# A graph network kernel on one core: tiles 4 to 15 of the count stage unrolled with two pairs of batches per window, one tile per loop turn, and ScalarE's row scaling in other portions

**Trace summary.** How to read it: one execution, slowest core, us unless ns; L and a number is a source line. 1 busy time by engine, 2 the same in 40 slices (tenths; PEclk the granted TensorE clock), 3 DMA queues, 4 the chain that set the end, 5 groups by cost and what they waited for, 6 DMA issues and landing times.

```text
span 8184.9 us, 162175 instructions
## 1 busy us (share of the span) xinstructions
PE 5648.1 (69%) x37232; PEld 4322.8 (53%) x37233; DVE 4565.1 (56%) x15998; ACT 3651.2 (45%) x11389; POOL 3173.8 (39%) x3146
## 2 busy tenths in 40 slices
PE   2566666666556666666666666666664499999999
PEld 1223333344344444444444444444443499999999
DVE  5776666666666666666666666666662322222222
ACT  3123333444667767676766666666651000000000
POOL 4113333433556666666666666666530000000000
PEclk5556566666778888888888888888885599999999
DMA  2001111111222232222222222222220299999998
GB/s 70 26 23 43 43 43 60 46 62 60 69 84 87 87 96 92 86 87 85 87 85 85 86 86 85 85 85 85 84 74 18 87 381 381 382 366 387 386 384 347
DMA packets 268152, 1083.18 MB, mean 132 GB/s; under 512 B 152902, under 2 KB 153926, under 8 KB 204102
## 3 DMA queue, kind: packets, MB, share of 16 engines
q1 hardware_dynamic: 152502, 968.66, 30.5%
q0 software_dynamic: 100352, 102.96, 7.0%
q10 hardware_dynamic: 14902, 8.11, 0.4%
HBM read 751.67 MB, written 327.81 MB: 132 GB/s over the span
## 4 chain that ended last, share of the span: by engine, by line
PE 44%; ACT 18%; issue 13%; DVEq 12%; DVE 11%; DMA 1%; ACTq 0%; SPq 0%
PE pw L832 19%; ACT rE L514 13%; PE pw L708 12%; PE pw L721 5%; PE pw L679 5%; ACT rB L544 4%; DVE rE L1094 3%; DVEq L1091 3%; DVEq L1134 3%; DVEq L1183 2%; DVE rE L1103 1%; PE pw L803 1%; DVE rE L1091 1%; DVE rA L1086 1%; DVEq L1094 1%
## 5 line engine op out<-in xcount | busy, mean ns | idle before, releaser
L470 POOL DMA_INDIRECT rE<-in_x,idx x3136 | 3171.7, 1011 | 2850.9 <-issue 968.8
L514 ACT ACTIVATE rE<-rE,cols 128x64 f32<-128x64 f32 x9408 | 2330.9, 338 | 9.5 <-DMA tab<-tab_d 9.5
L544 ACT CAST rB<-pw 128x792 bf16<-128x792 f32 x1568 | 1241.9, 813 | 2445.6 <-PE pw L721 1281.0
L708 PE MATMUL pw<-rE 128*128 128x193 f32 x7824 | 1832.6, 400 | 642.0 <-DVE rA L1086 632.8
L708 PEld LDWEIGHTS pw<-rE 128*128 128x128 f32 x7824 | 1708.2, 242 | 788.7 <-DVE rE L1155 687.8
L721 PE MATMUL pw<-rE 128*128 128x396 f16 x5120 | 1113.6, 351 | 749.7 <-ACT rB L544 619.4
L1103 DVE TENSOR_SCALAR rE<-iperm,gr 128x392 f16<-128x392 f16 x5120 | 1409.5, 316 | 1.2
L679 PE MATMUL pw<-rE 128*128 x2448 | 889.1, 466 | 638.8 <-DVE rE L1094 612.0
L721 PEld LDWEIGHTS pw<-rE 128*128 128x128 f16 x5120 | 458.2, 101 | 1301.6 <-ACT rB L544 878.9
L1091 DVE TENSOR_TENSOR rE<-iota,locol 128x256 f16 x1224 | 428.4, 350 | 1012.7 <-issue 449.0
L1094 DVE TENSOR_SCALAR rE<-iperm,gcol,wbase 128x392 f16 x2384 | 819.1, 385 | 5.0 <-issue 1.2
(11 more groups left out here) (224 smaller groups left out, 2088.1 us busy)
## 6 DMA issues: line engine op xcount, KB each, us to landing
rA<-count SPq DMA_DIRECT2D x392, 1568.0 KB, 8.4
count<-rB SPq DMA_DIRECT2D x98, 3136.0 KB, 10.0
rE<-in_x,idx POOLq DMA_INDIRECT x3136, 2.5
cols<-cols_d SPq DMA_DIRECT2D x98, 64.0 KB
cols_d<-rA SPq DMA_DIRECT2D x3, 1568.0 KB, 6.8
rA<-in_edge_attr ACTq DMA_DIRECT2D x1, 4608.0 KB
out<-gcol ACTq DMA_DIRECT2D x97, 32.0 KB, 5.8
rE<-in_x SPq DMA_DIRECT2D x24, 128.0 KB, 2.2
```

Of the source, the lines that this page charges most:

```text
L470: pool.indirect_dma_start(out=gath[:, s, u * CB + b, :], out_offset=None, in_=x, in_offset=bass.IndirectOffsetOnAxis(ap=idx[:, s, u * CB + ...
L514: ins = act.activation(wgath[:, u % 2, b, k * D:(k + 1) * D], gath[:, s, bb, :], ACT.Copy, scale=cols[:, s, 1 + k, bb:bb + 1])
L544: act.copy(stage[:, s, :, j * 2 * W:(j + 1) * 2 * W].rearrange("p h (w n) -> p w h n", w=2), pw[j % 2][:, :, 0:CW].rearrange("p w (h n) -> ...
L708: ins = pe.matmul(sums[:, 0:AW], onehot[:, bb, :], wgath[:, u % 2, bb, :], start=(bb == 0), stop=(bb == CB - 1))
```

**Timings so far.**

| | before |
|---|---|
| median of 3 runs | 8174.2 us |
| profiled execution: own time | 8186.71 us |
| profiled execution: span | 8184.9 us |
| mean granted clock of TensorE | 0.791 |
| busy: TensorE / weight load | 69% / 53% |
| busy: VectorE / ScalarE / GpSimd | 56% / 45% / 39% |
| chain that ended last, by engine | TensorE 44%, ScalarE 18%, issue 13%, VectorE's queue 12%, VectorE 11% |

**Reference program.**

```python
src, dst = ...                     # 400000 edges, sorted by dst; 12500 nodes
dst = (12500 * uniform ** 2.0)     # low node numbers get many more edges than high ones
# layer 0: Gaussian mixture convolution with 3 kernels
gauss = exp(sum(-0.5 * (attr - mu)**2 / (eps + sigma**2)))
msg = einsum('eko,ek->eo', (x[src] @ g).reshape(E, 3, 64), gauss)
aggr = segment_sum(msg, dst) / max(cnt, 1)
x = layernorm(x + silu(aggr + x @ root_w + bias + x))
# layer 1: two SAGE convolutions over the same edges
h = relu(x @ W_self1 + mean_over_edges(x[src], dst) @ W_neigh1 + b1)
x = layernorm(x + h @ W_self2 + mean_over_edges(h[src], dst) @ W_neigh2 + b2)
```

**Change tried.** Tiles 0 to 3 keep the loops over pairs. Tiles 4 to 15 run straight-line code with two pairs (four batches) per window, tiles 16 to 97 with one; the host-free tables get places for the wider range. VectorE's and TensorE's loops hold one tile per turn where they held two, so the buffer's slot is computed from t in a register, and VectorE loads all of a tile's table words at once. In the loop at a tile's end the next entry is loaded after the pairs have been issued, and the first entry comes with the tile's words. ScalarE scales 4, 2 and 2 of a chunk's batches (before the first, second and third cast) where it scaled 6 and 2.

```diff
-DT = 18
+DT = 4
+T4 = 16
 L = 40
-LP = L + 2
+LP = 2 * L + 4
...
             def load_cols(t, s):
-                sp.dma_start(cols[:, s], ...).then_inc(a_col[s], 16)
-                sp.dma_start(tab[0:1, s, :], tab_d[bass.ds(t, 1), :]).then_inc(a_col[s], 16)
+                sp.wait_ge(a_col, t * 32 + 1)
+                sp.sem_inc(s_tick[4], 1)
+                sp.dma_start(cols[:, s], ...).then_inc(a_col, 16)
+                sp.dma_start(tab[0:1, s * TW_:(s + 1) * TW_], tab_d[bass.ds(t, 1), :]).then_inc(a_col, 16)
...
                 if not last:
+                    sp.wait_ge(a_list, t + (base + 1))
+                    sp.sem_inc(s_tick[4], 1)
                     load_cols(t + (base + 2), s)
...
                     if ahead:
                         for v in range(2):
                             rows(s2, u2, v)
-                    if ahead:
-                        rows(s2, u2, 2)
                     for jj in range(4):
                         j = 4 * u + jj
-                        if ahead and jj == 1:
-                            rows(s2, u2, 3)
+                        if ahead and 1 <= jj <= 2:
+                            rows(s2, u2, jj + 1)
                         act.wait_ge(a_used, 2 * NU * i + (s * NU + j + RU + 1))
                         act.copy(stage[...], pw[j % 2][...]).then_inc(a_evac, 1)
...
-            def unit(t, n):
+            def unit(t, n, pairs_w):
                 g = t * NU + (n + 1)
                 pe.wait_ge(a_evac, g)
                 pe.wait_ge(a_pair, g)
                 for w in range(2):
-                    for b in range(2):
-                        r = 2 * (n % RU) + w
-                        ins = pe.matmul(pw[n % 2][:, w, 0:CW], lo1h[:, r, :, b], comp[:, r, b, :],
-                                        start=(b == 0), stop=(b == 1))
+                    for p in range(pairs_w):
+                        r = ((2 * n + w) * pairs_w + p) % (2 * RU)
+                        for b in range(2):
+                            ins = pe.matmul(pw[n % 2][:, w, 0:CW], lo1h[:, r, :, b], comp[:, r, b, :],
+                                            start=(p == b == 0), stop=(p == pairs_w - 1 and b == 1))
...
-            with pe.Fori(0, DT // 2, 1) as i:
-                for s in range(2):
-                    first_tile(i * 2 + s, s)
-            with pe.Fori(0, (NT - DT) // 2 - 1, 1) as i:
-                for s in range(2):
-                    tile_counts(i * 2 + (s + DT), s, False)
-            tile_counts(NT - 2, 0, False)
+            with pe.Fori(0, DT, 1) as i:
+                first_tile(i)
+            with pe.Fori(0, T4 - DT, 1) as i:
+                tile_counts(i + DT, 2)
+            with pe.Fori(0, NT - 1 - T4, 1) as i:
+                tile_counts(i + T4, 1)
             tile_counts(NT - 1, 1, True)
...
-            words = [dve.alloc_register(f"word{k}") for k in range(T_TILES)]
+            words = [dve.alloc_register(f"word{k}") for k in range(T_X + 2)]
...
-            def prepare(i, s, u, all_words=True):
+            def prepare(t, s, u):
                 if u == 0:
-                    dve.wait_ge(a_col[s], 32 * (i + 1))
+                    dve.wait_ge(a_col, t * 32 + 33)
                     dve.sem_inc(s_tick[3], 1)
-                    if all_words:
-                        dve.load(words, tab[0:1, s, T_WIN:T_TILES])
-                    else:
-                        dve.load(words[T_CHUNK:T_XT], tab[0:1, s, T_CHUNK:T_XT])
+                    dve.load(words, tab[0:1, bass.ds(s * TW_, T_X + 2)])
...
-            def tile_counts(i, s, last):
-                t = i * 2 + s
-                base_of(t, s, True)
+            def tile_counts(t, pairs_w, last=False):
+                s = slot_of(t)
+                base_of(t, pairs_w)
                 for u in range(U):
                     for n in range(u * NU // U, (u + 1) * NU // U):
-                        dve.wait_ge(a_used, t * NU + (n + 1))
+                        dve.wait_ge(a_used, t * NU + (n + 1 + RU - RU // pairs_w))
                         for w in range(2):
...
-                            ins = ones_at(2 * (n % RU) + w, s, j, at)
+                            for p in range(pairs_w):
+                                ins = ones_at((j * pairs_w + p) % (2 * RU), j, at + 2 * p)
                         ins.then_inc(a_pair, 1)
                     if u < U - 1:
-                        prepare(i, s, u + 1)
+                        prepare(t, s, u + 1)
+                for k in range(2):
+                    dve.reg_mov(xw[k], words[T_X + k])
                 with dve.Fori(0, dve.snap(words[T_XT], min_val=1, max_val=JW), 1) as e:
-                    dve.load(xw, tab[0:1, s, bass.ds(e * 2 + T_X, 2)])
...
-                    rest_of(b0, many, wbase[:, s, bass.ds(j, 1)])
+                    rest_of(b0, many, wbase[:, bass.ds(j, 1)])
+                    dve.load(xw, tab[0:1, bass.ds(s * TW_ + e * 2 + (T_X + 2), 2)])
+                    rest_used()
...
-            with dve.Fori(0, (NT - DT) // 2 - 1, 1) as i:
-                for s in range(2):
-                    tile_counts(i + DT // 2, s, False)
-            tile_counts(NT // 2 - 1, 0, False)
-            tile_counts(NT // 2 - 1, 1, True)
+            with dve.Fori(0, T4 - DT, 1) as i:
+                tile_counts(i + DT, 2)
+            with dve.Fori(0, NT - 1 - T4, 1) as i:
+                tile_counts(i + T4, 1)
+            tile_counts(NT - 1, 1, True)
```

More of the change, by code:

```diff
@@ L36 @@
 PK = 4096
-DT = 18
+DT = 4
+T4 = 16
 L = 40
-LP = L + 2
[L43 to L46, removed]
+LP = 2 * L + 4
+T_WIN, T_B0, T_CHUNK, T_TILES, T_XT = 0, 11, 12, 12 + U, 12 + U + U // 2
+PO = 256
+T_X = T_XT + 1
+TW_ = T_X + 2 * JW + 2
 LW = JW // 2
@@ L149, in gnn_kernel @@
         idx = sb("idx", [P, 2, KB], I32)
-        tab = sb("tab", [1, 2, TW_], I32)
+        tab = sb("tab", [1, 2 * TW_], I32)
         ftab = sb("ftab", [1, JW], I32)
@@ L165, in gnn_kernel @@
         win_g = sb("win_g", [P, JW])
-        wbase = sb("wbase", [P, 2, JW])
-        gr = sb("gr", [P, 2, 2 * LP])
-        lr = sb("lr", [P, 2, 2 * LP], BF16)
+        wbase = sb("wbase", [P, JW])
+        hand = sb("hand", [P, 3])
+        gr = sb("gr", [P, 2 * LP])
+        lr = sb("lr", [P, 2 * LP], BF16)
         fbase = sb("fbase", [P, 1])
@@ L222, in gnn_kernel @@
         a_idx = [sem(f"a_idx{s}") for s in range(2)]
-        a_col = [sem(f"a_col{s}") for s in range(2)]
+        a_col = sem("a_col")
         a_g = [[sem(f"a_g{s}{u}") for u in range(U)] for s in range(2)]
@@ L231, in gnn_kernel @@
         a_chunk = sem("a_chunk")
+        a_list = sem("a_list")
         a_ones = sem("a_ones")
@@ L346, in _ @@
             sp.wait_ge(s_tabs, 32)
+            sp.sem_inc(a_col, 1)
             for s in range(2):
@@ L529, in windows @@
                         if u2 == 0:
-                            act.wait_ge(a_col[s2], 32 * (i2 + 1))
+                            act.wait_ge(a_col, 64 * i2 + (32 * s2 + 33))
                             act.sem_inc(s_tick[2], 1)
@@ L547, in _ @@
             act.wait_ge(a_ones, 1)
-            act.wait_ge(a_col[0], 32)
+            act.wait_ge(a_col, 33)
             act.wait_ge(a_g[0][0], 16 * CB)
@@ L661, in _ @@
             pe.reg_mov(xk, 1)
-            words = [pe.alloc_register(f"word{k}") for k in range(T_X - T_XT)]
+            words = [pe.alloc_register(f"word{k}") for k in range(T_X + 1 - T_TILES)]
             def part_of(word, c, size, top):
@@ L693, in chunk @@
                 if u == 0:
-                    pe.wait_ge(a_col[s], 16 * t + (32 - 16 * s))
+                    pe.wait_ge(a_col, 32 * t + 33)
                     pe.sem_inc(s_tick[0], 1)
-                    pe.load(words, tab[0:1, s, T_XT:T_X])
-                many = part_of(words[T_TILES - T_XT + u // 2], u % 2, P, NT)
+                    pe.load(words, tab[0:1, bass.ds(s * TW_ + T_TILES, T_X + 1 - T_TILES)])
+                many = part_of(words[u // 2], u % 2, P, NT)
                 pe.wait_ge(a_wg, 4 * U * t + (8 * U + 4 * u + 4))
@@ L718, in unit, with next_of, first_tile @@
                 for w in range(2):
-                    for b in range(2):
-                        r = 2 * (n % RU) + w
-                        ins = pe.matmul(pw[n % 2][:, w, 0:CW], lo1h[:, r, :, b], comp[:, r, b, :],
-                                        start=(b == 0), stop=(b == 1))
-                        if n % (NU // U) == 0 and w == 0 and b == 0:
-                            ins.then_inc(a_chunk, 1)
+                    for p in range(pairs_w):
[3 more added lines that the diff above has]
+                                            start=(p == b == 0), stop=(p == pairs_w - 1 and b == 1))
+                            if n % (NU // U) == 0 and w == p == b == 0:
+                                ins.then_inc(a_chunk, 1)
                 ins.then_inc(a_used, 1)
-            def first_tile(t, s):
+            def next_of(t):
+                return pe.snap((t + 1) % 2, min_val=0, max_val=1)
```

(114 more changed lines are left out.)

29 lines of the change are left out of this document (14 added, 15 removed).

**After the run.** New time over old: 1.0719, so slower.

The changed kernel takes 8761.2 us (median of 8 runs, 8746.3 to 8778.6) against 8174.0 us before; the ratio is 1.0719 (95% interval 1.0707 to 1.073). It is 7% slower.

A forecast was written before the change was run, and what follows sets the result against it. VectorE was taken to set the pace in the loops over pairs, much of its time being no work. Savings of 324 (tiles 4 to 15), 60 (16 and 17) and 120 us (80 others) make 504 us less: 7670 us, range 7500 to 7840.

The forecast's parts named there:

- Tiles 4 to 15 at 66 us instead of 93, 324 us saved: Twelve tiles moved from loops over pairs to straight-line code with 64 pairs: 66 us each, about 93 before, saving 324 us.
- Tiles 16 and 17 at 58 us instead of 88, 60 us saved: These two tiles, with their leftover windows, fall from some 88 to 58 us: 60 us more saved.
- ScalarE's new order, 3 us saved per tile: In the other 80 tiles, a batch pair behind the first cast shortens TensorE's waits: 6 us, counted as 3 per tile.
- Registers, the jump and the words at the turn, 1.5 us per tile: Cost at each tile's turn of register slots, a backward jump and more words loaded: 1.5 us, leaving net 1.5 us gained.
- The warning of the prediction: Strongest way to slower: jump, loads and address arithmetic in series cost over 6 us per turn, ending near 8220 us; chance 0.04.
- the 384 us: The saving forecast for tiles 4 to 15 (324 us) and tiles 16 and 17 (60 us).
- the 240 us of the new order: The gain forecast from ScalarE's new order in the other 80 tiles, 3 us per tile.

**Why the prediction was wrong.**

The prediction was 7670 us, 504 us faster; the kernel became 587 us slower. The main cause is VectorE's wait for code. With one tile per turn its loop began a few instructions before the end of a piece of code, so at each of more than 90 turns it waited some 2.3 us after the jump back and some 5.4 us a few instructions later; in the trace each of these waits ends 1.4 to 1.7 us after a packet of code has landed in it. With 24 idle instructions put ahead of the loops, and nothing else changed, the kernel took 8091.6 us instead of 8761.2: these waits and what followed from them cost 670 us. The same wait could be made in the kernel before, by 64 idle instructions ahead of its loop: 8402.4 us instead of 8175.4. A second cause is ScalarE's new order of scaling rows: with the old order put back alone the kernel took 8540.5 us, 221 us less.

The Trainium skill ("Runtime: NRT & Kernel Launch", section "Instruction fetch mechanics") states that such an engine holds 512 instructions as two blocks of 256, and that a taken branch to code outside them waits for a DMA. Estimated by that rule, a loop of VectorE's length here (the trace records 313 instructions in the shortest turns) fits when it touches two blocks and is fetched again at every turn when it touches three. The traces agree: with the loops moved, the packets of code in tiles 18 to 97 fell from 400 to 5; and the loop of the kernel before, with over 600 instructions in a turn, had 278 packets there in either place.

Point by point:

- Tiles 4 to 15 at 66 us instead of 93, 324 us saved. The mechanism was right: they took 68.8 us as built, 63.8 us once the loops were moved. What was mis-sized is the time before, 88.1 us by the ends of the tiles: the rate had been read from a stretch that reaches into the heavier tiles ahead of them. The saving was 231 us, and 291 us with the loops moved.
- Tiles 16 and 17 at 58 us instead of 88, 60 us saved. They took 76 us before, and 84 us after (76 with the loops moved): no gain. The windows that need more than one pair, 9 in tile 16, run one after the other at the tile's end at 3.9 us each, 35 us that the forecast of 58 us had too little room for.
- ScalarE's new order, 3 us saved per tile. It has the wrong sign. The prediction saw that the last portion of rows would end later than the next chunk could start, but counted it as a smaller gain (a chunk is the set of matmuls that sums scaled rows into nodes). With the old order put back, the kernel gained 221 us, and 223 us on top of the moved loops: 2.7 us per tile lost in tiles 18 to 97. The waits for casts did fall, by 2.3 us per tile, but 3.1 us of waits for rows came, and the chunk matmuls behind them were busy 2.7 us longer, at a granted clock of 0.74 where the old order had 0.83.
- Registers, the jump and the words at the turn, 1.5 us per tile. This is the step that failed. The jump was priced from an idle time of 4.3 us at the turn of the kernel before, as if a jump cost the same wherever the loop lies. That idle time stands ahead of a tile's first chunk, where VectorE loads the tile's table words; what the jump costs was not in it. The jump cost 2.3 us at every second tile there (67.3 us in 59 tiles), 7.8 us with the second wait at every tile here ((117.3 + 265.4) / 49 in the stretch from 3000 to 6000 us), and nothing in the one-pair tiles with the loop moved. The words did weigh little: the idle time ahead of the first chunk was 2.36 us against 2.19 for even tiles, 5.45 against 4.29 for odd ones, 0.7 us per tile. The difference between odd and even tiles came from where the odd tiles' words lie: two slots hold the words by turns, and with 96 words between them instead of 85, both idle times were 2.4 us, and the kernel with moved loops and the old order took 7729.8 us instead of 7868.8.

The warning of the prediction, jump and loads of over 6 us at each turn, pointed the right way; it got 4 chances in 100. Its own sum does not come out: 6 us in 80 tiles are 480 us and would not eat the 384 us and the 240 us of the new order, and 8220 us would take some 8.4 us per tile. It was too low by half a thousand because ScalarE's order lost where it was to gain, and tiles 4 to 17 saved 216 us and not 384.

With both causes taken away (loops moved, old order) the kernel takes 7868.8 us, 0.9626 of the time before: the unrolled tiles give 292 us, and the 80 others 50.6 us each against 51.0. So the change holds a real gain, which the place of a loop and the order of ScalarE hid. TensorE's and ScalarE's loops had no part in the wait for code there: with VectorE's loops moved, the two queues that bring code carried 6 packets in tiles 18 to 97. Not settled is why the second wait is 5 us and not 2. In the one-pair tiles its packet of code starts only 3.0 to 4.4 us into the wait, against 0.2 to 0.9 us at the jump, while the packets of the store of 3.1 MB that was issued just before are moving; no run left that store out or moved it. Nor was it tested whether TensorE's wait for rows ahead of a chunk is what lowers its clock there, or something else that comes with the new order.

**What to carry to other kernels.**

When an engine idles right behind a jump back and again a few instructions later, for nothing that the profile shows, look whether packets of the instruction queue land inside these waits, and move the loop by some idle instructions: it costs one run and tells place from work. The number of packets alone does not tell: it was 371 in the old kernel at 8175 us and at 8402 us. Rewriting a loop also moves every loop behind it, so a measured loss need not belong to what was written. And before work is moved behind a consumer's wait, ask who waits for its last portion.

**What the runs showed of the hardware.**

- A loop's place in the program was worth 670 us of 8761 in one kernel and 227 us of 8402 in another, with the same work inside.
- Where the loop was no longer fetched, the jump back cost no wait: the idle time ahead of its first instruction fell from 117.3 us in 49 turns to 0.4 us in 56. In the changed kernel's straight-line loops every wait for code, 182 of them, ended 1.4 to 1.7 us after a packet of 8 KB had landed.
- VectorE idled 2.4 us where it loads 21 words into registers from the first slot and 5.5 us for a second slot 85 words on; with the slots 96 words apart both were 2.4 us, and the kernel took 139 us less. The kernel before shows a like difference (2.19 and 4.29 us, 17 words, slots 83 words apart), but its address was not varied.
- The same chunk of 16 fp32 matmuls took 2.89 us at a granted clock of 1.00 (2.4 GHz) and 4.56 us at 0.63. Two orders of ScalarE's work, with the same instructions, left 154 and 247 of 413 chunks at a clock of over 0.9.
